# Four instead of three of every 14 columns of the PNA edge blocks picked by TensorE, and ten gathered by GpSimd

## The chip, the cores and the metric

The kernel runs on one core of a Trainium2 chip. The metric is the device time of one execution in microseconds (us). The time before is the median of three runs.

## The reference

Four graph networks run one after the other on 3125 nodes with 64 features and 100,000 edges that are sorted by their target `dst`. The change touches the second, PNA, which has four layers. What a layer computes up to its node work:

```python
def _pna_layer(h, src, dst, WM, bM, ...):
    msg = jnp.concatenate([h[src], h[dst]], axis=1) @ WM + bM
    deg = jax.ops.segment_sum(jnp.ones(src.shape[0], h.dtype), dst, num_segments=n)
    s = jax.ops.segment_sum(msg, dst, num_segments=n)
    mean_sq = jax.ops.segment_sum(msg * msg, dst, num_segments=n) / denom
    mx = jnp.where(has, jax.ops.segment_max(msg, dst, num_segments=n), 0.0)
    mn = jnp.where(has, jax.ops.segment_min(msg, dst, num_segments=n), 0.0)
    ...
```

Aggregates, degree scalers, two batch norms and a residual follow. The other networks are an attention layer (GAT) ahead of PNA, two relational attention layers (RGAT) and a relational convolution (RGCN) behind it.

## The kernel before

The edges are padded to 128 x 784: each partition holds 784 consecutive edges, and a "column" is one edge in every partition. A PNA layer first multiplies all nodes by both halves of `WM`. The half for the source goes into `pna_table` in HBM and stays in SBUF as `Y`; the half for the target stays as `Bn`. What remains per edge is to fetch the 64 numbers of its source node and to run them through a segmented maximum, minimum (as the maximum of the negated row), sum and sum of squares along each partition.

The 784 columns are taken in blocks of `SMALLB` = 14, two blocks (h = 0 and 1) to a pair, 28 pairs to a layer. Of a block's 14 columns, the first `OWN` = 11 are **gathered**: GpSimd (POOL) issues one indirect DMA per column from `pna_table` into one of two landing buffers, `landing[0]` in `qsel` and `landing[1]` in `XT` (`block_rows`, `fetch` at L486). The last `PICK` = 3 are **picked** by TensorE, six columns for a pair at once. Node number = 25 x partition + slot. For each of the T = 25 slots, VectorE (DVE) compares the numbers of the pair's 6 x 128 picked edges, less 25 x partition, with the slot: a one-hot matrix of 6 x 128 columns in bf16 (`one_hot`, L1043). TensorE multiplies it with the slot's row of the table, which is kept as three bf16 parts that add up to the f32 value (`parts` in `Z` and `QN`): per slot 6 columns x 3 parts = 18 matmuls of 128x128 by 128x64, per pair 450 (`pick_rows`, L677). A matmul with zeros opens and closes the sum in `psH` (L672, L680). The one-hots stand in a ring of five buffers, three in `qx` and two in `tab`.

The numbers of the picked edges come from `in_pna_near`: ScalarE (ACT) issues a DMA that spreads one pair's numbers over all partitions (`load_near`, L827) and subtracts the partition's first node (`next_near`, L833).

ScalarE makes the messages: it writes each row negated, plain and squared into `msgs` (L881 to L883), for gathered rows from the landing buffer, for picked rows from `psH`. Its order in a pair is: gathered rows of h = 0, the next pair's edge numbers, picked rows of h = 0, picked rows of h = 1 once DVE has left that half of `msgs`, gathered rows of h = 1 (`pair_messages`).

DVE runs the recurrence: for each of the 14 columns two instructions of 128x128, a maximum (L1392) and a sum (L1396), each on the result of the column before. In between it makes the one-hots for the **next** pair: two per column in the first five columns of h = 0, then one per column until all 25 are made, in the sixth column of h = 1. Eight columns without one-hots end the pair. The 25 one-hots for a layer's first pair are made before the loop, and two tensor operations on `Bn` follow them. A pair's last DVE instructions hand the block to SyncE (SP), which stores the rows (`runs`).

What holds whom: POOL fetches a block once ScalarE has emptied the landing buffer two blocks back (`rows_free`, L507); TensorE starts a pair's picking once ScalarE has read the last one's rows from `psH` (`picked_free`); DVE starts a block once its messages stand (`msgs_ready`, L1385), and makes a one-hot once TensorE has used the one five before it (`onehot_used`, L1042).

Of the kernel before, what the change touches and what calls it, by code (L numbers as in the profile page):

```python
# [21 lines left out]
P = 128  # L22
# [7 lines left out]
F = 64  # L30
# [5 lines left out]
GROUPS = [range(k, min(k + G, T)) for k in range(0, T, G)]  # L36
BIG_GROUPS = [range(k, min(k + 2 * G, T)) for k in range(0, T, 2 * G)]
FIFTH = T // 5
PICK = 3
OWN = SMALLB - PICK  # L40
GPICK = 7
RING = 5
# [52 lines left out]
def gnn(nc, t):  # L95
    ctx = ExitStack()
    with ctx:
        def sb(name, shape, dt=f32):
            return ctx.enter_context(nc.sbuf_tensor(name, shape, dt))
# [52 lines left out]
        tab = sb("tab", [P, 2, REL * (F + 4)])  # L152
# [10 lines left out]
        before_c = sb("before_c", [P, PNA_W])  # L163
# [75 lines left out]
        def dst_scores(qw):  # L239
            return qx[:, 0:2 * BIGB * qw].rearrange("p (h j w) -> p h j w", h=2, j=BIGB)  # L240

        wm_two = tab[:, :, :].rearrange("p k w -> p (k w)")[:, 2 * PICK * P:2 * PICK * P + 4 * F]
        wmix_two = onehot[:, :, :].rearrange("p j r -> p (j r)")[:, 0:2 * F]

        RW = REL * F + F
# [2 lines left out]
        spare = gath[:, :, :, :].rearrange("p h j w -> p (h j w)")  # L249
        PAIR = 2 * PICK * P  # L250
        near_src = spare[:, T * F:T * F + PAIR].bitcast(i32)
# [3 lines left out]
                for k in range(RING)]  # L255
# [3 lines left out]
        qsel_flat = qsel[:, :, :, :].rearrange("p j k r -> p (j k r)")  # L259
        nothing = qsel_flat[:, 0:PICK * F].bitcast(bf16)  # L260
        landing = [x[:, 0:OWN * F].rearrange("p (j f) -> p j f", j=OWN)
                   for x in (qsel_flat[:, PICK * F:], XT[:, :, :].rearrange("p k n -> p (k n)"))]

# [14 lines left out]
        psH = ctx.enter_context(nc.psum_tensor("psH", [P, 512], f32))  # L278
        picked = psH[:, 0:2 * PICK * F].rearrange("p (h x) -> p h x", h=2)

# [1318 lines left out]
```

How the kernel before makes its waits and increments, by code:

```python
    def add(self, ins):  # L54
        ins.then_inc(self.sem, 1)
        self.n += 1
# [2 lines left out]
    def wait(self, n=None):  # L59
        self.eng.wait_ge(self.sem, self.n if n is None else n)
# [284 lines left out]
        def meet(eng, who):  # L345
            eng.sem_inc(arrived, 1)
            eng.wait_ge(go[who], 1)
            eng.sem_clear(go[who])
# [1 line left out]
        def meet_sp(sp):  # L351
            sp.wait_ge(arrived, 4)
            sp.sem_clear(arrived)
            for s in stage_sems:
                sp.sem_clear(s)
            for s in go.values():
                sp.sem_inc(s, 1)
# [15 lines left out]
            def edge_pass(w, n, spread=None, qw=0, key=None):  # L373
                if spread is not None:
                    sv, qv = spread.rearrange("(p c) w -> p c w", p=P), dst_scores(qw)
                    sp.wait_ge(spread_out[key], 16 * T)
                    for h in range(2):
                        sp.dma_start(qv[:, h], sv[:, h * n:h * n + n, :]).then_inc(spread_in[h], 16)
                for h in range(2):
                    sp.sem_inc(runs_free[h], 1)
                rv = runs[w][0:EP, :].rearrange("(p c) w -> p c w", p=P)
                with sp.Fori(0, pairs(n) - 1) as b:
                    for h in range(2):
                        sp.wait_ge(block_done[h], b + 1)
                        sp.dma_start(rv[:, cols(b, h, n), :], run_rows(w, n)[:, h]).then_inc(runs_stored[h], 16)
                        if spread is not None:
                            sp.dma_start(qv[:, h], sv[:, cols(b + 1, h, n), :]).then_inc(spread_in[h], 16)
```

## Time and profile before

| | |
|---|---|
| median of 3 runs | 8297.11 us (8295.6 to 8301.09) |
| the profiled execution, its own time | 8316.29 us |
| its span, first to last instruction | 8314.5 us |
| mean granted TensorE clock | 0.705 of full speed |
| VectorE (DVE) busy | 5826.6 us (70%) |
| GpSimd (POOL) busy | 5530.6 us (67%) |
| TensorE matmuls (PE) busy | 3044.1 us (37%) |
| ScalarE (ACT) busy | 1077.4 us (13%) |

Busy time is the sum of an engine's instructions over the whole span and says nothing of which engine was waited for. That is read from the chain of work that ended last, which the profile follows backward from the last instruction, and from the engines' timelines in one stage. Gaps inside an engine's timeline carry the name of what ended them, as far as the semaphore events tell.

### The profile page before, as it was taken

Reading aid. Unit: us, or ns where it says so; the run is one execution under the profiler, and the core shown is the slowest. Engines: PE = TensorE matmul, PEld = TensorE weight load, DVE = VectorE, ACT = ScalarE, POOL = GpSimd, SP = SyncE. Lnnn points to the kernel's source line nnn. Section 1 sums busy time; section 2 is a strip of 40 time slices with the busy share of each in tenths; the row PEclk is TensorE's granted clock in tenths of the full one; section 3 lists DMA queues with packets and bytes.
Section 4 is the critical chain, followed back from the end, with each engine's and each line's share of the span. In section 5 each row is a group of like instructions: output and inputs, shape, how many; then the busy total and the mean of one; then the engine's idle time right before and its main releaser. Section 6 shows DMA issues by size and latency. Waiting matters only on the chain.

```text
span 8314.5 us, 183595 instructions
## 1 busy us (share of the span) xinstructions
PE 3044.1 (37%) x68209; PEld 2672.4 (32%) x68209; DVE 5826.6 (70%) x20147; ACT 1077.4 (13%) x2576; POOL 5530.6 (67%) x5711
## 2 busy tenths in 40 slices
PE   3766366655666556664666640000010000100000
PEld 3766355545555545553555530000000000000000
DVE  6877588886888778886888856777747777433232
ACT  0000022222222212221222210000000000000000
POOL 4677577763777547772777627777667777377776
PEclk9888788887888878887888875555555555555555
DMA  2233244441444324442444422222222222221121
GB/s 97 73 81 81 59 145 168 166 165 60 168 165 163 132 96 165 162 167 83 141 165 164 165 73 67 66 67 70 62 77 70 71 70 65 62 53 52 50 52 47
DMA packets 299211, 853.21 MB, mean 103 GB/s; under 512 B 121431, under 2 KB 122408, under 8 KB 269528
## 3 DMA queue, kind: packets, MB, share of 16 engines
q1 hardware_dynamic: 93976, 593.04, 18.1%
q0 software_dynamic: 184096, 199.72, 12.4%
q10 hardware_dynamic: 21024, 59.38, 2.2%
q14 instruction: 100, 0.82, 0.0%
q8 instruction: 15, 0.25, 0.0%
HBM read 289.31 MB, written 562.03 MB: 102 GB/s over the span
## 4 chain that ended last, share of the span: by engine, by line
POOL 35%; DVE 35%; issue 17%; PE 8%; DMA 3%; DVEq 1%; ACT 1%; SPq 0%; POOLq 0%; ACTq 0%
POOL gath L486 32%; DVE rows L1392 10%; DVE rows L1396 10%; DVE qx L1043 6%; PE psH L677 4%; DVE tab L1043 3%; PE psO L762 1%; POOL qsel L486 1%; POOL nodes L486 1%; DVEq L1042 1%; DMA gath<-rgcn_table,reli 1%; DVE msgs L1254 1%; DVE Z L961 1%; DMA rgat_table<-tab 1%; DVE fa L1013 1%
## 5 line engine op out<-in xcount | busy, mean ns | idle before, releaser
L486 POOL DMA_INDIRECT gath<-rgat_table,reli x1568 | 1499.8, 956 | 498.9 <-issue 498.9
L486 POOL DMA_INDIRECT qsel<-pna_table,srci x1232 | 1200.6, 974 | 772.9 <-issue 372.8
L677 PE MATMUL psH<-Z,qx 128*128 128x64 bf16 (+1 forms) x23100 | 1513.6, 204 | 346.0 <-DVE qx L1043 341.9
L677 PEld LDWEIGHTS psH<-Z,qx 128*128 128x128 bf16 x23100 | 1356.8, 105 | 484.1 <-DVE qx L1043 481.4
L486 POOL DMA_INDIRECT XT<-pna_table,srci x1232 | 1195.7, 971 | 375.5 <-issue 369.7
L1392 DVE SCALAR_TENSOR_TENSOR rows<-rows,negs_now,msgs 128x128 f32<-128x128 f32 x3136 | 1083.2, 345 | 158.2 <-ACT msgs L883 107.2
L677 PE MATMUL psH<-QN,qx 128*128 128x64 bf16 x10080 | 1162.4, 204 | 0.0
L677 PE MATMUL psH<-Z,tab 128*128 128x64 bf16 (+1 forms) x15400 | 995.1, 200 | 251.8 <-DVE tab L1043 249.8
L1396 DVE SCALAR_TENSOR_TENSOR rows<-rows,cont_now,msgs 128x128 f32<-128x128 f32 x3136 | 1081.9, 345 | 0.0
L677 PEld LDWEIGHTS psH<-QN,qx 128*128 128x128 bf16 x10080 | 994.0, 106 | 0.0
L677 PEld LDWEIGHTS psH<-Z,tab 128*128 128x128 bf16 x15400 | 871.1, 103 | 329.0 <-DVE tab L1043 328.0
L486 POOL DMA_INDIRECT gath<-rgcn_table,reli x784 | 750.6, 957 | 319.8 <-issue 242.0
L1043 DVE TENSOR_SCALAR qx<-gath 128x768 bf16<-128x768 bf16 x1680 | 669.8, 410 | 175.6 <-PE psH L677 10.0
L486 POOL DMA_INDIRECT gath<-gat_table,srci x588 | 585.3, 995 | 264.1 <-issue 178.6
L690 PE MATMUL psT<-ident,before_c 128*68 128x128 f32 (+1 forms) x3 | 1.3, 443 | 2073.6 <-DVEq L982 2073.6
L677 PE MATMUL psH<-QN,tab 128*128 128x64 bf16 x6720 | 738.8, 199 | 0.0
L1054 DVE TENSOR_TENSOR_SCAN rows<-decay,rows,msgs 128x28 f32<-128x28 f32 x3808 | 683.7, 261 | 8.2 <-DVE msgs L961 0.3
L690 PEld LDWEIGHTS psT<-ident,before_c 128*68 128x68 f32 (+1 forms) x3 | 0.4, 149 | 2074.2 <-DVEq L982 2074.2
L677 PEld LDWEIGHTS psH<-QN,tab 128*128 128x128 bf16 x6720 | 634.5, 102 | 0.1
L1043 DVE TENSOR_SCALAR tab<-gath 128x768 bf16<-128x768 bf16 x1120 | 444.4, 405 | 113.2 <-PE psH L677 5.1
L961 DVE TENSOR_TENSOR msgs<-gath,extra_now 128x896 f32<-128x896 f32 x56 | 62.1, 1109 | 634.8 <-DMA gath<-rgcn_table,reli 634.8
L781 PE MATMUL psT<-ident,rows 128*64 128x128 f32 x1 | 0.4, 420 | 1011.7 <-DVEq L982 1011.7
(319 smaller groups left out, 7003.3 us busy)
## 6 DMA issues: line engine op xcount, KB each, us to landing
runs<-rows SPq DMA_DIRECT2D x224, 1792.0 KB
runs<-rows SPq DMA_DIRECT2D x56, 1008.0 KB
gath<-in_pna_near ACTq DMA_DIRECT2D x116, 384.0 KB
runs<-rows SPq DMA_DIRECT2D x28, 924.0 KB
qx<-rgat_spread SPq DMA_DIRECT2D x56, 448.0 KB, 5.4
gath<-rgat_table,reli POOLq DMA_INDIRECT x1568, 2.5
runs<-rows SPq DMA_DIRECT2D x56, 448.0 KB
qsel<-pna_table,srci POOLq DMA_INDIRECT x1232
```

What stands on the lines that cost most here:

```text
L486: pool.indirect_dma_start(dst, None, table, bass.IndirectOffsetOnAxis(ap=idx, axis=0), **({} if bound is None else dict(bounds_check=bound ...
L677: last = nc.tensor.matmul(psH[:, c * w:(c + 1) * w], hots[s % RING][:, c * P:(c + 1) * P], part[:, s, :], start=False, stop=False)
L690: nc.tensor.transpose(psT[0][0:a.A, 0:P], before_c[:, 0:a.A], ident[:, :])
L762: nc.tensor.matmul(psO[k % 2][:, 0:3 * F], XT[:, k % 2, i * P:(i + 1) * P], wu[:, i, :, :].rearrange("p g n -> p (g n)"), start=(i == 0), ...
L961: st.do(V.tensor_tensor(out, a, b, op))
L1013: st.do(V.tensor_reduce(fa[:, :], of.rearrange("p t f -> p f t"), AX.X, ALU.add))
L1042: dve.wait_ge(onehot_used, u * T + s + 1)
L1043: V.tensor_scalar(hots[s % RING], of, float(s), None, ALU.is_equal).then_inc(onehot_ready, 1)
L1054: return V.tensor_tensor_scan(out, data0, data1, initial, op0, op1)
L1254: st.add(V.tensor_tensor(oh_q[:, h], iota_e, bc(q_now[:, :].unsqueeze(1), [P, P, BIGB]), ALU.is_equal))
L1392: st.add(V.scalar_tensor_tensor(rv[:, h, j, 0:2 * F], before[:, 0:2 * F], negs_now[:, h * n + j:h * n + j + 1], mv[:, h, j, 0:2 * F], ALU. ...
L1396: st.add(V.scalar_tensor_tensor(rv[:, h, j, 2 * F:], before[:, 2 * F:], cont_now[:, h * n + j:h * n + j + 1], mv[:, h, j, F:], ALU.mult, A ...
```

## The change

`PICK` goes from 3 to 4, and with it `OWN` from 11 to 10. A pair then has 8 picked columns and 20 gathered ones. A one-hot has 1024 columns, a slot 24 matmuls, a pair 600. The zero matmul covers all 512 columns of `psH`. All of these follow from the two constants, in the PNA stage alone: `GPICK` of the GAT stage stays 7.

The ring's last two buffers now fill `tab` up to column 1024, where `wm_two`, the two halves of `WM` for the product that opens a layer, stood from column 768. `wm_two` moves to `before_c`, which PNA doesn't use otherwise.

```diff
-PICK = 3
+PICK = 4
 OWN = SMALLB - PICK
...
-        wm_two = tab[:, :, :].rearrange("p k w -> p (k w)")[:, 2 * PICK * P:2 * PICK * P + 4 * F]
+        wm_two = before_c[:, 0:4 * F]
```

No instruction changes its place. What changes is their sizes and, on POOL and TensorE, their number. On DVE, the head of a pair in the PNA loop: `negs_now`, `cont_now` and `msgs` are the recurrence's masks and messages, `gath` holds the edge numbers. Before:

```order
L1392 SCALAR_TENSOR_TENSOR rows<-rows,negs_now,msgs 128x128
L1396 SCALAR_TENSOR_TENSOR rows<-rows,cont_now,msgs 128x128
L1042 ISA
L1043 TENSOR_SCALAR qx<-gath 128x768
L1042 REGISTER_ALU
L1043 TENSOR_SCALAR qx<-gath 128x768
L1392 SCALAR_TENSOR_TENSOR rows<-rows,negs_now,msgs 128x128
L1396 SCALAR_TENSOR_TENSOR rows<-rows,cont_now,msgs 128x128
```

And now:

```order
L1392 SCALAR_TENSOR_TENSOR rows<-rows,negs_now,msgs 128x128
L1396 SCALAR_TENSOR_TENSOR rows<-rows,cont_now,msgs 128x128
L1042 ISA
L1043 TENSOR_SCALAR qx<-gath 128x1024
L1042 REGISTER_ALU
L1043 TENSOR_SCALAR qx<-gath 128x1024
L1392 SCALAR_TENSOR_TENSOR rows<-rows,negs_now,msgs 128x128
L1396 SCALAR_TENSOR_TENSOR rows<-rows,cont_now,msgs 128x128
```

The recurrences and the waits stand as they stood, and each one-hot between them is a third wider.

On ScalarE, in the middle of a pair: the next pair's edge numbers, their load, and the picked rows of h = 0.

```order
 L832 ISA
-L833 ACTIVATE gath<-gath,first_node 128x768
+L833 ACTIVATE gath<-gath,first_node 128x1024
 L834 REGISTER_ALU
 L827 ISA
-L827 DMA gath<-in_pna_near 128x768
-L881 ACTIVATE msgs<-psH 128x3x64
-L882 ACTIVATE msgs<-psH 128x3x64
-L883 ACTIVATE msgs<-psH 128x3x64
+L827 DMA gath<-in_pna_near 128x1024
+L881 ACTIVATE msgs<-psH 128x4x64
+L882 ACTIVATE msgs<-psH 128x4x64
+L883 ACTIVATE msgs<-psH 128x4x64
```

The picked trios grow from 3 to 4 columns, and the gathered trios around them shrink from 11 to 10.

## Rows read from the trace of the kernel before

**Rows 1.** The page: busy time of each engine; the chain by line.
```profile
PE 3044.1 (37%) x68209; PEld 2672.4 (32%) x68209; DVE 5826.6 (70%) x20147; ACT 1077.4 (13%) x2576; POOL 5530.6 (67%) x5711
...
POOL gath L486 32%; DVE rows L1392 10%; DVE rows L1396 10%; DVE qx L1043 6%; PE psH L677 4%; DVE tab L1043 3%; PE psO L762 1%; POOL qsel L486 1%; POOL nodes L486 1%; DVEq L1042 1%; DMA gath<-rgcn_table,reli 1%; DVE msgs L1254 1%; DVE Z L961 1%; DMA rgat_table<-tab 1%; DVE fa L1013 1%
```

**Rows 2.** Windows: length, then PE, PEld, DVE, ACT, POOL busy, clock, DMA, GB/s.
```profile
1058.30:1839.60 781.30, 492.72 (x12204) 431.54 (x12204) 676.05 (x2188) 196.21 (x458) 581.23 (x601) 0.86 0.46 163
2030.70:2816.60 785.90, 494.55 (x12204) 435.03 (x12204) 680.62 (x2187) 196.43 (x459) 581.78 (x601) 0.86 0.46 162
3007.10:3795.50 788.40, 497.39 (x12204) 437.79 (x12204) 683.18 (x2187) 196.55 (x459) 582.41 (x601) 0.85 0.46 162
3985.50:4775.70 790.20, 492.09 (x12203) 431.15 (x12203) 684.54 (x2187) 195.61 (x455) 581.02 (x601) 0.86 0.46 161
```

**Rows 3.** POOL's groups, first PNA loop: busy, mean ns | idle before, releasers.
```profile
L486 POOL DMA_INDIRECT XT<-pna_table,srci x304 | 293.8, 966 | 92.7 <-issue 90.5 <-ACTq L896 2.1
L486 POOL DMA_INDIRECT qsel<-pna_table,srci x297 | 287.5, 968 | 98.1 <-issue 92.1 <-ACTq L896 6.1
```

**Rows 4.** DVE's timeline in one pair: start us, us, operation [idle before <-releaser].
```profile
1407.86 0.34 DVE L1392 SCALAR_TENSOR_TENSOR rows<-rows,negs_now,msgs 128x128 f32<-128x128 f32 x1
...
1409.13 0.35 DVE L1392 SCALAR_TENSOR_TENSOR rows<-rows,negs_now,msgs 128x128 f32<-128x128 f32 x1
...
1413.70 0.36 DVE L1043 TENSOR_SCALAR qx<-gath 128x768 bf16<-128x768 bf16 x1
...
1414.71 0.36 DVE L1043 TENSOR_SCALAR qx<-gath 128x768 bf16<-128x768 bf16 x1
...
1415.72 0.61 DVE L1043 TENSOR_SCALAR qx<-gath 128x768 bf16<-128x768 bf16 x1
...
1416.97 0.61 DVE L1043 TENSOR_SCALAR tab<-gath 128x768 bf16<-128x768 bf16 x1
...
1436.07 0.35 DVE L1392 SCALAR_TENSOR_TENSOR rows<-rows,negs_now,msgs 128x128 f32<-128x128 f32 x1 [1.07 <-ACT msgs L883]
```

**Rows 5.** ScalarE's timeline at the end of that pair.
```profile
1432.05 0.34 ACT L883 ACTIVATE msgs<-psH 128x192 f32<-128x192 f32 x1
1435.26 0.33 ACT L881 ACTIVATE msgs<-psH 128x192 f32<-128x192 f32 x1 [2.87 <-DVEq L69]
```

**Rows 6.** POOL's timeline beside the two long one-hots.
```profile
1415.18 0.96 POOL L486 DMA_INDIRECT qsel<-pna_table,srci  x1 [0.31 <-issue]
1416.45 0.95 POOL L486 DMA_INDIRECT qsel<-pna_table,srci  x1 [0.30 <-issue]
```

**Rows 7.** The page: the one-hots of 768 columns, busy, mean ns | idle before.
```profile
L1043 DVE TENSOR_SCALAR qx<-gath 128x768 bf16<-128x768 bf16 x1680 | 669.8, 410 | 175.6 <-PE psH L677 10.0
...
L1043 DVE TENSOR_SCALAR tab<-gath 128x768 bf16<-128x768 bf16 x1120 | 444.4, 405 | 113.2 <-PE psH L677 5.1
```

**Rows 8.** Groups by form, DVE, 209.5 to 225.4 us: one-hots of 896 columns.
```profile
L1043 DVE TENSOR_SCALAR qx<-qsel 128x896 bf16<-128x896 bf16 x15 | 5.7, 393 | 4.0 <-PE psH L677 4.0
```

**Rows 9.** TensorE's timeline: every third matmul, at the low and at the full clock.
```profile
1410.17 0.24 PE L677 MATMUL psH<-QN,qx 128*128 128x64 bf16 x1
...
1410.33 0.24 PE L677 MATMUL psH<-QN,qx 128*128 128x64 bf16 x1
...
1412.88 0.19 PE L677 MATMUL psH<-QN,qx 128*128 128x64 bf16 x1
...
1412.97 0.19 PE L677 MATMUL psH<-QN,qx 128*128 128x64 bf16 x1
```

**Rows 10.** The window of that pair's first 6 us, columns as in rows 2.
```profile
1406.50:1412.50 6.00, 5.33 (x92) 4.94 (x93) 5.36 (x19) 2.36 (x5) 4.59 (x5) 0.50 0.84 333
```

**Rows 11.** DVE's timeline ahead of the first loop: first and last one-hot, first recurrence.
```profile
1040.51 1.13 DVE L1043 TENSOR_SCALAR qx<-gath 128x768 bf16<-128x768 bf16 x3 [0.41 <-DVEq L1363]
...
1053.19 0.36 DVE L1043 TENSOR_SCALAR tab<-gath 128x768 bf16<-128x768 bf16 x1 [0.15 <-PE psH L677]
...
1058.34 0.35 DVE L1392 SCALAR_TENSOR_TENSOR rows<-rows,negs_now,msgs 128x128 f32<-128x128 f32 x1 [0.68 <-ACT msgs L882]
```

## The prediction, made blind

> **What bounds the kernel now.** I read the page first [rows 1]. VectorE (DVE) is busy 70% of the span and GpSimd (POOL) 67%, so the page alone could make either the bound. The chain of work that ended last, split by line, separates them: POOL's share of it is line L486 with `gath` (32%), the gathers of the later attention and relation stages, which the change does not touch; the PNA gathers (`qsel`) hold 1%. The PNA recurrences L1392 and L1396 hold 10% each and the one-hot line L1043 holds 6% and 3%. So in the PNA loops the chain runs on DVE.
>
> Then the four PNA loops by window, each from the first recurrence of pair 0 to the first recurrence of pair 27 [rows 2]: 781.3, 785.9, 788.4 and 790.2 us. Each holds 27 pairs of blocks that make one-hots, 108 in all, and 3145.8 us / 108 = 29.13 us a pair. POOL is busy 581 us of 781, and POOL's groups in the first loop [rows 3] show where the rest goes: nearly all idle time is "issue", 0.30 us in front of each of 601 gathers. So a gather costs (581.3 + 182.6) / 601 = 1.27 us, and 22 of them 28.0 us. That is only 1.1 us less than a pair: POOL is a close second. It is nevertheless the one that waits (ACTq L896, 8.2 us in this loop: ScalarE had not yet emptied a landing buffer).
>
> The timeline of DVE inside one pair [rows 4] shows an engine without a real wait. An iteration with two one-hots takes 1.27 us (L1392 at 1407.86 to L1392 at 1409.13), one with a single one-hot 1.01 us (1413.70 to 1414.71). Only the turn of the loop shows a gap, 1.07 us in front of 1436.07. The row names ScalarE's L883 as releaser. I read it otherwise: what DVE waits for there (`msgs_ready`, 16b+8) is complete before the previous pair ends, and the trio that starts at 1435.26 [rows 5] is the other half's, which itself starts only after DVE's last recurrence. DVE spends the gap on its own semaphores, step reset and branch.
>
> **One-hots and collisions.** The last thing to see is the duration of a one-hot. Undisturbed it is 0.36 us; at 1415.72 and 1416.97 it is 0.61 us [rows 4]. Beside them POOL's gathers start at 1415.18 and 1416.45 [rows 6]: the stretched ones start 0.5 us into a gather, pair after pair, because a stretched iteration (1.25 us) has just POOL's beat (1.27 us). Over all 2800 the mean is (1680 x 410 + 1120 x 405) / 2800 = 408 ns [rows 7], so collisions cost 48 ns each on average, 25 x 0.048 = 1.2 us a pair.
>
> **The change, part by part.**
>
> *Gathers, 22 to 20 a pair.* POOL saves 2 x 1.27 = 2.54 us a pair, 112 pairs, 284 us of POOL time. On the path: 0. What hides it is DVE's 29.13 us, and POOL already waited. POOL's pair falls to 25.4 us and it waits longer for ScalarE. Were DVE not the bound, this would be the gain (a rival below).
>
> *One-hots, 768 to 1024 columns.* No row has 1024 columns. The nearest are the GAT stage's with 896: 393 ns, in a stretch without collisions [rows 8], against 360 ns with 768. So 128 columns cost 33 ns, 256 cost 66 ns, and 25 one-hots 1.65 us a pair. They are issued by the bound engine and nothing covers them: 108 x 1.65 = 178 us. The low end would be no cost at all, if extra columns rode in the fixed part of the instruction; the step from 768 to 896 excludes that. The high end is proportional, 0.36 x 256/768 = 0.12 us each, or 324 us; the same step speaks against it. I take 66 ns, the nearest row.
>
> *Collisions.* A one-hot in flight longer is met more often: from start to next start it holds DVE about 0.27 us, then 0.34, a factor 1.24. Gathers come less often: 22 in 29.1 us, then 20 in 30.8, a factor 0.86. The product is 1.07, so I leave the 1.2 us a pair unchanged and cost the difference at 0. Bounds: all of it gone, -1.2 us a pair (-130 us); doubled, +130 us.
>
> The stretch of the one-hot beside a gather is what the row shows, 0.25 us. The Trainium skill, "SBUF — State Buffer", section "SBUF: two separate sides", says that VectorE in a two-port mode and GpSimd hold a shared port pair exclusively, and whoever comes second waits until the other's whole instruction has ended. By that rule the present kernel would lose far more than it does, and the sum would come out at 8359 us instead; that is the third rival below.
>
> *Matmuls, 450 to 600 a pair.* Three take 0.16 us when the granted clock is 0.50 (1.2 GHz; 1410.17 to 1410.33) and 0.09 us at 2.4 GHz (1412.88 to 1412.97) [rows 9]. A one-hot feeds 18 of them now, 0.96 or 0.54 us; then 24, 1.28 or 0.72 us. DVE makes one per 1.08 us over most of the pair, so at 2.4 GHz TensorE keeps up. At the start it does not: TensorE has had nothing to do during the eight iterations without one-hots that end a pair, the first 6 us run at clock 0.50 [rows 10], and DVE makes two one-hots per 1.41 us there. The ring holds five, so the tenth one-hot needs the fifth step done, 1.2 + 5 x 1.28 = 7.6 us after the pair's start at the low clock throughout, against DVE's own 6.8 us (four iterations of 1.41, and 1.1 in the fifth). With the clock rising after 6 us the fifth step ends near 6.8 us. So the wait lies between 0 and 0.8 us a pair; I take 0.08 us, 8 us in all, because the rise usually comes in time.
>
> *The first unit of each layer.* Its 25 one-hots are made before the loop, 12.7 us from 1040.51 to 1053.19 [rows 11], 24 steps of 0.53 us, and that is TensorE's time for 18 matmuls: DVE waits for the ring there. With 24 each of the 20 steps behind the ring's start costs 6 x 0.029 = 0.17 us more, 3.5 us, and a little more at the low clock: 4 us a layer, 16 us. The two tensor operations and the recurrence at 1058.34 [rows 11] queue behind it on DVE. The gathers of the first block are off the path there, and there is one fewer.
>
> *ScalarE.* Picked rows 192 to 256 columns, gathered ones 704 to 640, near copy 768 to 1024 columns, its load 384 to 512 KB once a pair. ScalarE is busy 196 us of 781 [rows 2], and the trio that DVE does need at the turn ends at 1432.39, 3.7 us before the recurrence at 1436.07 [rows 4, 5]. Cost 0; if my reading of the 1.07 us gap is wrong, three activations with 64 columns more (a tenth of a microsecond each at the most) add 0.3 us a pair, 32 us. The moved buffers (`wm_two` to `before_c`, the ring, `nothing`) change addresses only, and one small memset grows: 0.
>
> **Sum.** 178 + 0 + 8 + 16 + 0 = +202 us. The profiled execution took 8316.29 us (span 8314.5) and would become 8518; the median of the three runs shown is 19 us lower, 8297.11, and the forecast is given on it: **8499 us**, 2.4% slower. A measurement of this kernel tells some 0.2% (17 us) from no change.
>
> **Rivals.**
> 1. *Collisions thin out.* POOL now pauses several microseconds a pair, and a DVE iteration of 1.08 us (or 1.33 stretched) no longer matches POOL's 1.27 us beat. For it: the lock of beats in [rows 4, 6]. Against: longer one-hots. All gone: 202 - 130 = +72, 8369 us. Chance 0.10.
> 2. *Collisions double, or the ring waits grow to 0.8 us and more a pair.* For it: a stretched iteration now outlasts POOL's beat by 0.06 us and so stays in the bad phase for some iterations. +130: 8629 us. Chance 0.15.
> 3. *A whole-instruction lock.* A one-hot that meets a gather would wait half of 0.97 us, 25 x 0.74 x 0.48 = 8.9 us a pair at POOL's busy share of 0.74; with 20 gathers in 31 us the share is 0.63, which gives 1.3 us a pair back, -140 us: 8359 us. The 1.2 us that the means show speaks against it. Chance 0.03. It is the mechanism of the SBUF page of the Trainium skill.
> 4. *TensorE becomes the bound.* If its clock stayed at 1.2 GHz, 600 matmuls take 32 us, with start and end 34.5 us a pair: +5.4 x 108 = +580, 8880 us. Against: mean clock 0.85 to 0.86 in the loops [rows 2], and a denser feed now. Chance 0.03.
> 5. *The other side: gathers set the beat after all.* If the landing of rows, not DVE, closed each block, the pair would lose up to 2.54 us: -284, 8013 us. It decides if DVE waits at L1385 for more than the 1.65 us that the one-hots add. Chance 0.03: the trace has DVE without such a wait in steady pairs.
> 6. *Nothing moves*, the columns hidden and the gathers too: 8297 us. Chance 0.02.
>
> **Numbers.** The forecast has 0.64: its own range is 8435 to 8590 (collisions half or one and a half times the present, ring 0 to 0.4 us). Slower by over 0.2%: 0.64 + 0.10 + 0.15 + 0.03 + 0.03 = 0.95; faster 0.03; within 0.2% 0.02. The range 8405 to 8610 takes in the forecast's own and the nearer parts of rivals 1 and 2.
>
> **What would show each step.** One-hots of 1024 columns at 425 ns undisturbed. A pair of 30.9 us. POOL idle before gathers for ScalarE, 4 us and more a pair. Waits of L1043 for TensorE in the loop under 0.1 us a pair, all at the ninth and tenth one-hot. The first unit 16.5 us long. It is wrong if DVE's gap at the turn of the loop grows, if the mean one-hot lies far from 475 ns, or if pairs end up below 29.5 us.

## The result, and the profile after

The changed kernel takes **8505.03 us** (median of four runs, 8499.73 to 8514.06), the kernel before 8297.18 us (four runs): a ratio of 1.0251 [1.0233, 1.0269], 2.5% slower. The profiled execution took 8514.06 us with a span of 8512.1, against 8316.29 and 8314.5 before.

The page of the changed kernel, the busy times and the chain by line:

```profile
PE 3484.9 (41%) x85009; PEld 3120.6 (37%) x85009; DVE 6012.6 (71%) x20147; ACT 1098.2 (13%) x2576; POOL 5451.2 (64%) x5487
...
POOL gath L486 32%; DVE rows L1392 10%; DVE rows L1396 9%; PE psH L677 7%; DVE qx L1043 6%; DVE tab L1043 4%; PE psO L762 1%; POOL nodes L486 1%; DVEq L1042 1%; DVE msgs L1254 1%; DVE Z L961 1%; DMA rgat_table<-tab 1%; PE psT L755 1%; DVE fa L1013 1%; DMA gath<-rgcn_table,reli 0%
```

Against [rows 1], DVE has 186 us more of work and POOL 79 us less. The PNA gathers have left the chain, and the matmuls of the picking (L677) hold 7% of it instead of 4%. The four PNA loops by window, columns as in [rows 2]:

```profile
1057.00:1890.70 833.70, 598.06 (x16254) 536.07 (x16254) 728.73 (x2187) 201.21 (x459) 556.04 (x544) 0.89 0.42 155
2084.10:2914.40 830.30, 602.50 (x16254) 543.98 (x16254) 724.13 (x2191) 201.71 (x462) 557.34 (x543) 0.89 0.43 155
3108.30:3937.00 828.70, 602.52 (x16254) 544.38 (x16254) 723.24 (x2188) 201.07 (x459) 556.94 (x544) 0.89 0.43 156
4131.80:4960.00 828.20, 606.39 (x16254) 549.36 (x16254) 722.36 (x2187) 200.71 (x458) 553.68 (x543) 0.89 0.42 156
```

From first recurrence to first recurrence the 108 pairs take 3320.0 us, 30.74 us each, where they took 29.13. That is 174 of the 198 us. The stretches between the loops hold the first units and grew by 11.6 us in sum; up to the first loop it is 1.3 us less. The last 13 us are in the relational stages behind PNA, which both kernels run alike: from the last recurrence to the end it takes 3520.5 and 3533.6 us in these two executions, and between 3512.8 and 3544.4 us over all the profiled executions below, so 13 us there tell nothing.

The one-hots and the gathers on the page (columns as in [rows 7]):

```profile
L486 POOL DMA_INDIRECT qsel<-pna_table,srci x1120 | 1129.0, 1008 | 1050.7 <-ACTq L896 385.9
...
L486 POOL DMA_INDIRECT XT<-pna_table,srci x1120 | 1174.9, 1049 | 364.9 <-issue 363.7
...
L1392 DVE SCALAR_TENSOR_TENSOR rows<-rows,negs_now,msgs 128x128 f32<-128x128 f32 x3136 | 1083.5, 346 | 156.4 <-ACT msgs L882 112.9
...
L1043 DVE TENSOR_SCALAR qx<-gath 128x1024 bf16<-128x1024 bf16 x1680 | 773.3, 471 | 179.2 <-PE psH L677 14.2
...
L1043 DVE TENSOR_SCALAR tab<-gath 128x1024 bf16<-128x1024 bf16 x1120 | 517.0, 469 | 119.7 <-PE psH L677 11.6
```

A one-hot takes 471 or 469 ns on average instead of 410 or 405. The idle time in front of it hardly moved (175.6 to 179.2 and 113.2 to 119.7 us), so DVE pays in duration, not in waiting. A gather takes longer than in [rows 3], though there are fewer. Single rows on DVE inside a pair:

```profile
1716.48 0.68 DVE L1043 TENSOR_SCALAR qx<-gath 128x1024 bf16<-128x1024 bf16 x1
...
1717.81 0.43 DVE L1043 TENSOR_SCALAR qx<-gath 128x1024 bf16<-128x1024 bf16 x1
...
1718.88 0.43 DVE L1043 TENSOR_SCALAR tab<-gath 128x1024 bf16<-128x1024 bf16 x1
```

and on POOL around them:

```profile
1715.88 1.03 POOL L486 DMA_INDIRECT XT<-pna_table,srci  x1 [0.30 <-issue]
1717.22 1.14 POOL L486 DMA_INDIRECT XT<-pna_table,srci  x1 [0.30 <-issue]
...
1722.58 1.03 POOL L486 DMA_INDIRECT XT<-pna_table,srci  x1 [0.30 <-issue]
1728.00 1.12 POOL L486 DMA_INDIRECT qsel<-pna_table,srci  x1 [4.39 <-ACTq L896]
```

The long one-hot starts 0.60 us into a gather, where those of [rows 4, 6] started 0.54 and 0.52 us into theirs. The one at 1717.81 starts at the same point, 0.59 us into the next gather, and takes its 0.43 us; there the gather is the long one, 1.14 us. The one at 1718.88 starts 0.22 us into this gather:

```profile
1718.66 0.94 POOL L486 DMA_INDIRECT XT<-pna_table,srci  x1 [0.30 <-issue]
```

Here neither is longer than usual. Later POOL waits 4.39 us for ScalarE to empty a landing buffer: its spare time is real, and nothing uses it.

### The profile page after: what moved, and what is told of

The parts are those of the page before. It is cut to its first block, busy times and chain, and to the rows that moved or that the text cites. A ratio compares the mean times of both kernels' runs of the same rounds, so it can differ in the third digit from the quotient of the medians.

```text
span 8512.1 us, 216971 instructions
## 1 busy us (share of the span) xinstructions
PE 3484.9 (41%) x85009; PEld 3120.6 (37%) x85009; DVE 6012.6 (71%) x20147; ACT 1098.2 (13%) x2576; POOL 5451.2 (64%) x5487
## 4 chain that ended last, share of the span: by engine, by line
DVE 35%; POOL 33%; issue 16%; PE 11%; DMA 3%; DVEq 1%; ACT 1%; SPq 0%; POOLq 0%; ACTq 0%
POOL gath L486 32%; DVE rows L1392 10%; DVE rows L1396 9%; PE psH L677 7%; DVE qx L1043 6%; DVE tab L1043 4%; PE psO L762 1%; POOL nodes L486 1%; DVEq L1042 1%; DVE msgs L1254 1%; DVE Z L961 1%; DMA rgat_table<-tab 1%; PE psT L755 1%; DVE fa L1013 1%; DMA gath<-rgcn_table,reli 0%
## 5 line engine op out<-in xcount | busy, mean ns | idle before, releaser
L677 PE MATMUL psH<-Z,qx 128*128 128x64 bf16 (+1 forms) x29820 | 1800.7, 202 | 197.2 <-DVE qx L1043 195.7
L486 POOL DMA_INDIRECT qsel<-pna_table,srci x1120 | 1129.0, 1008 | 1050.7 <-ACTq L896 385.9
L677 PEld LDWEIGHTS psH<-Z,qx 128*128 128x128 bf16 x29820 | 1660.0, 104 | 333.1 <-DVE qx L1043 332.0
L677 PE MATMUL psH<-QN,qx 128*128 128x64 bf16 x13440 | 1457.1, 202 | 0.0
L677 PEld LDWEIGHTS psH<-QN,qx 128*128 128x128 bf16 x13440 | 1294.5, 104 | 0.0
L677 PE MATMUL psH<-Z,tab 128*128 128x64 bf16 (+1 forms) x19880 | 1147.8, 196 | 150.0 <-DVE tab L1043 147.4
L677 PEld LDWEIGHTS psH<-Z,tab 128*128 128x128 bf16 x19880 | 1029.3, 100 | 218.8 <-DVE tab L1043 215.7
L1043 DVE TENSOR_SCALAR qx<-gath 128x1024 bf16<-128x1024 bf16 x1680 | 773.3, 471 | 179.2 <-PE psH L677 14.2
L677 PE MATMUL psH<-QN,tab 128*128 128x64 bf16 x8960 | 896.1, 195 | 0.0
L677 PEld LDWEIGHTS psH<-QN,tab 128*128 128x128 bf16 x8960 | 807.2, 99 | 0.0
L1043 DVE TENSOR_SCALAR tab<-gath 128x1024 bf16<-128x1024 bf16 x1120 | 517.0, 469 | 119.7 <-PE psH L677 11.6
```

What stands on the lines that cost most here:

```text
L486: pool.indirect_dma_start(dst, None, table, bass.IndirectOffsetOnAxis(ap=idx, axis=0), **({} if bound is None else dict(bounds_check=bound ...
L677: last = nc.tensor.matmul(psH[:, c * w:(c + 1) * w], hots[s % RING][:, c * P:(c + 1) * P], part[:, s, :], start=False, stop=False)
L1043: V.tensor_scalar(hots[s % RING], of, float(s), None, ALU.is_equal).then_inc(onehot_ready, 1)
```

## The experiments

The first theory (A) was that of the forecast: DVE's one-hots set the loop, and what counts is their width. The rivals were that the collisions with gathers (B) or TensorE's matmuls and their ring (C) carried a share of the loss. "A pair" below is the mean distance of the 108 pairs' first recurrences in the profiled execution, "stretched" the one-hots of a pair over 0.12 us longer than an undisturbed one. Ratios are to the kernel before, on the same chip. It took 8305.36 us beside the experiments on the width, with ten gathers and with two picked columns, 8324.58 us beside those with 18 matmuls, with one gather and without any step wait, and 8308.99 us beside the rest, so a time in microseconds is to be read against these.

### The width alone

```diff
-        wm_two = tab[:, :, :].rearrange("p k w -> p (k w)")[:, 2 * PICK * P:2 * PICK * P + 4 * F]
+        wm_two = before_c[:, 0:4 * F]
+        WIDE = 1024
-        near = spare[:, T * F + PAIR:T * F + PAIR + PAIR // 2].bitcast(bf16)
+        near = spare[:, T * F + PAIR:T * F + PAIR + WIDE // 2].bitcast(bf16)
```

(and the ring likewise; eleven gathers and 18 matmuls a slot stay)

> Only the width: 11 gathers, 3 picked columns and 18 matmuls per slot as before, but every one-hot has 1024 columns (the last 256 compare zeros that nobody reads). Theory (DVE bounds the PNA loop and pays each column of a one-hot): 108 pairs x 25 x 0.066 us = 178 us slower than before, 8475 us, up to 30 us more if the wider one-hots meet more of the unreduced gathers. Rival (gathers or matmuls set the pair): near 8297 us, since neither was touched.

Measured: 8487.69 us, 1.0219 [1.0202, 1.0236], a pair 30.78 us, 5.04 stretched (before: 4.57). The width alone gives the changed kernel's pair, 30.74 us. It also shows what lengthened the gathers, since their number is the same here. POOL's groups in the stretch of the first loop, eleven gathers a block:

```profile
L487 POOL DMA_INDIRECT XT<-pna_table,srci x303 | 312.3, 1031 | 92.3 <-issue 92.0 <-ACTq L897 0.3
L487 POOL DMA_INDIRECT qsel<-pna_table,srci x297 | 302.1, 1017 | 111.4 <-issue 90.2 <-ACTq L897 21.1
```

966 and 968 ns in [rows 3] became 1031 and 1017. So wider one-hots slow the gathers as well.

### The width undone, the matmuls kept

```diff
+        HOT = 6 * P
+        narrow = [x[:, 0:HOT] for x in ring]
-                    one_hot(ring, near, 0, s)
+                    one_hot(narrow, near[:, 0:HOT], 0, s)
```

(the changed kernel; columns 6 and 7 are picked with the one-hots of 4 and 5, so their rows are not the reference's)

> The changed kernel without the width: ten gathers, 24 matmuls per slot, but one-hots of 768 columns (the last two of a pair's eight picked columns use the one-hots of two others, so that their rows are those of other nodes). Theory: the 178 us are gone, what is left is the longer first unit (13 us) and a little ring waiting: 8310 us, 8290 to 8330 by collisions. Rival (the 24 matmuls cost the time): stays near 8500 us. Rival (fewer gathers are worth something by themselves): below 8280 us.

Measured: 8343.75 us, 1.0045 [1.0028, 1.0062]; a pair 29.29 us, 3.64 stretched. Ring waits appear at the eighth to tenth one-hot: the idle time in front of a pair's one-hots is 2.80 us, where the kernel before has 2.51. That is 0.29 us a pair or 31 us in all, and the first unit stays at 16.0 us. The time is 38 us over the kernel before and 14 us above the expected range: the matmuls cost something once the one-hots no longer hide them. In the changed kernel, with 2.54 us, the one-hots hide all but 0.03 us of it.

### The changed kernel with 18 matmuls

```diff
-                        for c in range(n):
+                        for c in range(6 if w == F else n):
```

(two picked columns of each pair are not computed)

> The changed kernel without the matmuls of a pair's seventh and eighth picked column (their rows are zeros): 18 matmuls per slot, everything else as changed. Theory: only the first unit of each layer is TensorE's, 3.2 us shorter each: 13 us faster than the changed kernel, 8492 us. Rival (TensorE's 150 more matmuls a pair carry a good part of the loss): 60 us faster and more.

Measured: 8519.28 us, 1.0232 [1.0214, 1.025], a pair 30.87 us. By the ratios that is 0.2% under the changed kernel, and the intervals overlap; the trace shows the first unit back at 12.4 us and the pair no shorter. It has 5.67 stretched one-hots a pair against 4.95; without what the stretching adds, the pairs are 29.55 and 29.60 us. So (C) holds for the 12 us by which the first units grew and for next to nothing in the loops. The chain by line had suggested more. Here is its path through the changed kernel from 1397 us on:

```profile
1397.72 0.44 DVE qx L1043
1398.16 0.05 issue
1398.21 8.25 PE psH L677 x240
1406.46 0.01 issue
1406.47 0.68 DVE qx L1043
```

It leaves DVE at the pair's first one-hot, runs 8.25 us through TensorE (ten one-hots by 24 matmuls) and comes back at the one-hot at 1406.47. But that is the pair's twelfth, and its buffer is free once the seventh is used. TensorE's last matmul for the seventh is this one, which ends at 1404.35:

```profile
1404.16 0.19 PE L677 MATMUL psH<-QN,qx 128*128 128x64 bf16 x1
```

So the buffer had been free for 2.1 us. The chain put the start down to the last matmul that had ended before it, that of the tenth one-hot, and DVE waited for none: this part of TensorE's share is no path at all.

### Fewer gathers, nothing else

```diff
-                for j in range(own):
+                for j in range(own if b_first(b) or n != SMALLB or table is not pna_table else 10):
```

(before, from the second pair on ten of the eleven gathers of a block; the last row of a block is stale. A second kernel has 1 in place of 10.)

> The kernel before, with one gather per block left out from the second pair on (the eleventh row of a block is then an old one). Theory: DVE bounds, so only collisions can answer: 8297 us, from 8270 to 8310. Rival (gathers set the beat): 2 x 1.27 us x 108 pairs = 274 us faster, or the 1.1 us a pair by which POOL stands closest: at most 119 us faster, 8180 us.

> The kernel before with a single gather per block from the second pair on (ten rows of a block are old ones). It prices all collisions of one-hots with gathers. Theory: they cost what the stretched one-hots show, 4.6 of 25 a pair by 0.21 us each, so 28.16 us a pair instead of 29.13: 105 us faster, 8200 us. Rival (gathers set the beat somewhere): more than 130 us faster. Rival (collisions are only a change of where DVE waits): no change.

Measured: with ten 8294.26 us, 0.9987 [0.9978, 0.9997], a pair 28.95 us, 3.81 stretched; with one 8232.38 us, 0.9892 [0.9875, 0.9908], a pair 28.17 us, 0.68 stretched. Both pairs follow from the collisions: (4.57 - 3.81) x 0.25 = 0.19 us and (4.57 - 0.68) x 0.25 = 0.97 us less than 29.13. Ten of eleven gathers gone are worth what their collisions were worth and no more. That fits (A), with (B) as a small second term.

### Two picked columns

```diff
-PICK = 3
+PICK = 2
```

> The other direction: two columns picked, twelve gathered. DVE would need 29.13 - 1.65 = 27.5 us a pair, POOL 24 x 1.27 = 30.5 us. Theory: POOL becomes the bound, 30.5 us a pair, 108 x 1.4 = 150 us slower than before and about 10 us back in the first unit: 8440 us. Rival (POOL not close to binding): DVE's pace, 178 us faster, 8120 us.

Measured: 8468.56 us, 1.0194 [1.0177, 1.0211]; a pair 30.20 us, no collisions. Its chain by line, and DVE's first recurrence:

```profile
POOL gath L486 32%; POOL XT L486 11%; POOL qsel L486 11%; DMA XT<-pna_table,srci 3%; DMA qsel<-pna_table,srci 3%; ACT msgs L882 2%; ACT msgs L883 2%; PE psO L762 1%; POOL nodes L486 1%; DMA gath<-rgcn_table,reli 1%; DVE msgs L1254 1%; DVE Z L961 1%; PE psT L755 1%; DMA rgat_table<-tab 1%; DVE fa L1013 1%
...
L1392 DVE SCALAR_TENSOR_TENSOR rows<-rows,negs_now,msgs 128x128 f32<-128x128 f32 x3136 | 1088.5, 347 | 605.8 <-ACT msgs L881 506.5
```

DVE has left the chain and waits 506.5 us for messages, which wait for rows: 24 gathers x 1.26 us = 30.2 us, the pair. So three was the balance point: one fewer and POOL bounds, one more and DVE pays for its width. The loss is 163 us where 143 were expected, and its parts differ from the expected ones. The pairs are shorter (30.2 against 30.5 us) and give 116 us. The last pair of each layer, which makes no one-hots and is not among the 108, was not counted: it takes 26.5 us instead of 18.3, 33 us in all.

### DVE without its step wait

If DVE is the bound, its wait for its own last recurrence before a one-hot should be a gain, and with a lighter DVE four picked columns should beat three.

```diff
-                            st.wait()
```

(in the kernel before, then in the changed one)

> The kernel before (3 picked, 11 gathered), without the wait of DVE for its own sum recurrence at the end of every column: the next column's two recurrences wait for their own predecessors only, as their own waits already say. A column shortens from 0.65 to about 0.54 us, one with a one-hot from 1.01 to about 0.82. DVE alone would need some 24.5 us a pair. Theory: then POOL is the bound, 22 gathers of 1.27 us or 28.0 us a pair: 110 to 130 us faster than before, 8185 us. Rival (POOL's 28.0 us were not a bound): 450 us faster.

> The same edit on the changed kernel (4 picked, 10 gathered). DVE alone some 26.1 us a pair, POOL 20 gathers of 1.27 to 1.33 us or 25.4 to 26.6 us. Theory: with DVE lightened the gathers are the bound, and the same change that cost 208 us is now a gain: 26.3 to 27.3 us a pair, 8050 to 8120 us, some 100 us below the three-picked kernel with this edit. Rival (TensorE's matmuls at the low clock fill the ring and hold DVE): 28 us a pair and more, no gain over the three-picked kernel.

Measured: **8616.32 us**, 1.0354 [1.0336, 1.0371] with three picked, 8490.65 us, 1.0195 [1.0178, 1.0212] with four. The first expectation failed by 430 us and in sign. The page of the kernel with three picked:

```profile
POOL gath L486 32%; POOL qsel L486 16%; POOL XT L486 13%; DMA qsel<-pna_table,srci 2%; PE psO L762 1%; POOL nodes L486 1%; DVE msgs L1254 1%; DVE Z L961 1%; DMA rgat_table<-tab 1%; DVE fa L1013 1%; PE psT L755 0%; DMA runs<-rows 0%; PE psO L642 0%; DMA gath<-rgcn_table,reli 0%; PE psO L764 0%
...
L486 POOL DMA_INDIRECT qsel<-pna_table,srci x1232 | 1464.9, 1189 | 724.6 <-issue 373.3
...
L1392 DVE SCALAR_TENSOR_TENSOR rows<-rows,negs_now,msgs 128x128 f32<-128x128 f32 x3136 | 1075.3, 343 | 987.8 <-ACT msgs L881 893.2
...
L1043 DVE TENSOR_SCALAR qx<-gath 128x768 bf16<-128x768 bf16 x1680 | 633.7, 387 | 11.7 <-PE psH L677 9.8
```

The idle time in front of the one-hots did go (175.6 to 11.7 us), and DVE then waits 893.2 us for messages instead. Gathers average 1.13 us, and 22 x (1.13 + 0.30) = 31.5 us is the pair, 31.43. POOL in one stretch:

```profile
1427.26 1.19 POOL L486 DMA_INDIRECT qsel<-pna_table,srci  x1 [0.30 <-issue]
1428.75 3.90 POOL L486 DMA_INDIRECT qsel<-pna_table,srci  x1 [0.30 <-issue]
1432.95 0.94 POOL L486 DMA_INDIRECT qsel<-pna_table,srci  x1 [0.30 <-issue]
```

and DVE beside it, the first and the last of the 16 recurrences of the columns without one-hots, which start every 0.26 us with no gap:

```profile
1427.54 0.35 DVE L1392 SCALAR_TENSOR_TENSOR rows<-rows,negs_now,msgs 128x128 f32<-128x128 f32 x1
...
1431.48 0.34 DVE L1396 SCALAR_TENSOR_TENSOR rows<-rows,cont_now,msgs 128x128 f32<-128x128 f32 x1
```

The gather ends at 1432.65, 0.83 us after the last recurrence's end, not much less than a whole gather. So an unbroken run of recurrences seems to hold a gather off; with the step wait, DVE pauses once a column and the gathers go through in 0.94 us. This gather is the longest of the loops, not a typical one: the held gathers of the 108 pairs have a median of 2.32 us.

With POOL as the bound the change has the other sign, 8616 to 8491 us. That much of the idea held. The absolute time did not: it is 370 us above the expected range, since gathers average 1.213 us and 20 x (1.213 + 0.30) = 30.3 us is that kernel's pair.

### The step wait left out in one place at a time

The next theory was that gaps matter only where recurrences follow each other bare. Three kernels:

```diff
-                            st.wait()
+                            if h:
+                                st.wait()
```

(the changed kernel: none in the first block of a pair)

> Four picked columns, and DVE's wait at the end of a column left out in the 14 columns of h = 0 only, which all carry one-hots. The first kernels without that wait had gathers of 3.9 us beside DVE's unbroken run of recurrences in the eight columns without one-hots. Theory (a run of recurrences without a gap keeps a gather from finishing): here no gather is over 1.5 us in the loops, DVE needs 30.74 - 2.7 = 28.0 us a pair and POOL 20 x 1.4 = 28.0 us, the pair lasts 28.2 us: 8205 us against 8300, the first version below both kernels. Rival (any denser DVE slows all gathers alike): pairs of 29.5 us and more, 8340 us.

```diff
-                            st.wait()
+                            if not one_hots or s < T:
+                                st.wait()
```

(the kernel before: none in the bare columns)

> The kernel before, with that wait left out only in the eight columns without one-hots. DVE alone would gain 8 x 0.11 = 0.9 us a pair. Theory (starved gathers): one gather of 3.9 us beside each run, POOL 22 x 1.27 + 2.9 = 30.9 us a pair: slower than before by 100 to 190 us. Rival (no starving, DVE bounds): 90 us faster.

```diff
-                            st.wait()
+                            if not one_hots or s >= T:
+                                st.wait()
```

(the changed kernel: none in the columns with one-hots)

> As e9, but the wait is left out in all 20 columns that carry one-hots and kept in the eight bare ones. DVE alone 26.9 us a pair. Theory: POOL is the bound with 20 gathers of 1.4 to 1.45 us, 28 to 29 us a pair: 8190 to 8270 us, no better than e9 by more than 15 us. Rival (DVE still bounds): 27 us a pair, 8080 us.

Measured: 8236.97 us, 0.9916 [0.9901, 0.9931] for the first; 8379.68 us, 1.0086 [1.0066, 1.0106] for the second; 8229.55 us, 0.9908 [0.9893, 0.9922] for the third. The wait taken out in the bare columns alone makes the kernel slower: a pair 29.46 us, and once in each pair a gather like these of POOL:

```profile
1407.26 2.31 POOL L486 DMA_INDIRECT XT<-pna_table,srci  x1 [0.30 <-issue]
...
1437.75 2.32 POOL L486 DMA_INDIRECT XT<-pna_table,srci  x1 [0.30 <-issue]
...
1466.99 2.32 POOL L486 DMA_INDIRECT XT<-pna_table,srci  x1 [0.30 <-issue]
```

The last recurrence of the run beside the first of them is this one:

```profile
1408.42 0.34 DVE L1396 SCALAR_TENSOR_TENSOR rows<-rows,cont_now,msgs 128x128 f32<-128x128 f32 x1
```

It ends at 1408.76, and the gather at 1409.57. So it is in every pair of this kernel and of the two without any step wait, 324 in all: one gather is in flight when the run ends, and it ends 0.81 to 0.83 us after the last recurrence, however early in the run it started. Its length follows from its start alone, 2.05 to 3.34 us here, with a median of 2.58. That is the expected sign at less than the expected size (71 us, not 100 to 190), as the expectation had taken the longest gather, 3.90 us, for the rule. All gathers average 1.04 us, and 22 x 1.34 = 29.5 us is the pair.

Kept in the bare columns and taken out in the others, the wait makes four picked columns faster than the kernel before. The bound is then POOL again: gathers of 1.11 us, 20 x 1.41 = 28.2 us against a pair of 28.12. With the wait left out in h = 0 alone it is 20 x 1.40 = 28.0 us against 27.96, but the expectation that no gather would take over 1.5 us failed: 39 in the loops do, up to 2.09 us. In the third kernel the gathers that run beside one-hots take 1.16 us and those beside the bare columns 0.97. Its page tells them apart by landing buffer only:

```profile
L486 POOL DMA_INDIRECT qsel<-pna_table,srci x1120 | 1340.5, 1197 | 694.7 <-DMA pna_table<-Y 354.5
...
L486 POOL DMA_INDIRECT XT<-pna_table,srci x1120 | 1147.8, 1025 | 341.3 <-issue 341.0
```

### Three picked columns, one-hots in another rhythm

Rival (B) said that collisions come from a match of beats. A one-hot per column and a stretch of 0.25 us make a DVE iteration as long as POOL's; two one-hots in every second column do not.

```diff
-                            for _ in range((2 if j < 5 and not h else 1) if one_hots and s < T else 0):
+                            for _ in range(min(T - s, 2 if j % 2 == 0 or (j == 1 and not h) else 0) if one_hots else 0):
```

> The kernel before with all waits, but with the one-hots in twos, in every second column (and in the second column of h = 0), which spares the gap in front of seven single ones: DVE 29.13 - 0.6 = 28.5 us a pair, POOL 28.0. Theory: 8240 us, 65 us faster, 8200 to 8280 by collisions. Rival (TensorE is fed later and ends too late for ScalarE): no gain.

Measured: 8233.18 us, 0.9907 [0.9893, 0.9922]; a pair 28.30 us, and 0.49 stretched one-hots instead of 4.57. The chain by line and the groups of DVE:

```profile
POOL gath L486 33%; POOL qsel L486 15%; POOL XT L486 14%; PE psO L762 1%; POOL nodes L486 1%; DMA gath<-rgcn_table,reli 1%; DVE msgs L1254 1%; DVE Z L961 1%; DMA rgat_table<-tab 1%; DVE msgs L961 1%; DVE fa L1013 1%; PE psT L755 1%; PE psO L642 0%; DMA runs<-rows 0%; PE psO L764 0%
...
L1392 DVE SCALAR_TENSOR_TENSOR rows<-rows,negs_now,msgs 128x128 f32<-128x128 f32 x3136 | 1091.2, 348 | 291.6 <-ACT msgs L881 167.6
...
L1043 DVE TENSOR_SCALAR qx<-gath 128x768 bf16<-128x768 bf16 x1680 | 572.2, 368 | 121.1 <-PE psH L677 8.2
```

The same instructions in another order: the one-hots in `qx` average 368 ns instead of 410, and the chain now runs on POOL, 22 x 1.285 = 28.3 us. Two things were taken off DVE at once, the collisions (4.1 x 0.25 = 1.0 us a pair) and idle time in front of one-hots (2.51 to 1.64 us, as the second of two has none). The pair fell by only 0.83 us, since POOL bounds it, so how much each is worth alone is not shown. Of the kernels run that compute what the reference does, this one and the two with four picked columns and the wait left out in part are the fastest, 0.8 to 0.9% under the kernel before and not to be told from each other. Four picked columns in this rhythm, where DVE and POOL would be lighter at once, were not tried.

## Why the prediction was right or wrong

**The bound.** The forecast put DVE's own instructions as the bound of the loops, with POOL 1.1 us behind. It stands: of two kernels that give POOL less to do and DVE nothing more, one gained 11 us and one 92, both by their collisions; and the kernels that relieved DVE met POOL at once.

**The width.** Forecast 66 ns a one-hot, 178 us. Undisturbed one-hots went from 0.360 to 0.427 us, 67 ns, and the loops grew by 174 us. The experiment with the width alone gave a ratio of 1.0219, some 182 us. Over 2700 one-hots 67 ns are 181 us; collisions gave 11 us back and the ring took 3, which makes the loops' 174. The price of 33 ns for 128 columns, read from the GAT stage [rows 8], carried over.

**Collisions.** Forecast unchanged, 1.2 us a pair. The means give (471 - 427) = 44 ns each where it was 48, 1.1 us a pair; 4.95 stretched of 25 against 4.57. The product of the two factors came out near enough, and neither thinning nor doubling happened (rivals 1 and 2).
**The matmuls in the loop.** Forecast 0.08 us a pair, 8 us. The idle time in front of a pair's one-hots grew by 0.03 us, 3 us in all: an over-sized term. The place was right, the ninth and tenth one-hot. The kernel with narrow one-hots loses 0.29 us at the eighth to tenth, so it is the longer one-hots that cover most of it.

**The first units.** Forecast 4 us a layer, 16 us, and a length of 16.5 us. Measured 15.8, 15.9, 15.8 and 16.2 against 12.7, 12.8, 12.6 and 13.6, so 12 us in all. That it is TensorE's time is shown by the 18 matmuls, which bring it back to 12.4. The added wait sits in front of single one-hots, here the fourth from last and the last, in rows 0.70 to 0.75 us apart:

```profile
1049.64 0.43 DVE L1043 TENSOR_SCALAR qx<-gath 128x1024 bf16<-128x1024 bf16 x1 [0.27 <-PE psH L677]
...
1051.84 0.43 DVE L1043 TENSOR_SCALAR tab<-gath 128x1024 bf16<-128x1024 bf16 x1 [0.32 <-PE psH L677]
```

**The gathers.** Forecast off the path: right. Their size was wrong: POOL's pair was to fall to 25.4 us, and it is 20 x 1.325 = 26.5 us in the first loop (556.0 us busy and 164.6 us of issue over 544 gathers), because the wider one-hots slowed each gather by 0.05 us. Its wait for ScalarE is 385.9 us / 108 = 3.6 us a pair, not "4 us and more". This missed step cost nothing here. Gathers that VectorE lengthens are also what made the two experiments without any step wait miss by 431 and 370 us.

**The gap at the turn.** It was read as DVE's own. DVE's timeline at one turn of the changed kernel:

```profile
1705.57 0.35 DVE L1396 SCALAR_TENSOR_TENSOR rows<-rows,cont_now,msgs 128x128 f32<-128x128 f32 x1
1706.98 0.35 DVE L1392 SCALAR_TENSOR_TENSOR rows<-rows,negs_now,msgs 128x128 f32<-128x128 f32 x1 [1.07 <-ACT msgs L882]
```

and ScalarE's:

```profile
1706.17 0.38 ACT L881 ACTIVATE msgs<-psH 128x256 f32<-128x256 f32 x1 [2.51 <-DVEq L69]
1706.45 0.38 ACT L882 ACTIVATE msgs<-psH 128x256 f32<-128x256 f32 x1
1706.71 0.39 ACT L883 ACTIVATE msgs<-psH 128x256 f32<-128x256 f32 x1
```

The trio's last activation ends at 1707.10, after DVE has begun, so DVE cannot have waited for the trio. The activations grew from 0.34 to 0.38 us and the gap stayed at 1.07: the releaser that the row names (L883 before, L882 now) is only the last one to fall into the gap.

**The sum.** +202 forecast, +208 by the medians. The loops (174 against 186) and the first units (12 against 16) came out 16 us lower than forecast, and what fills the difference is the 13 us of a tail that the change does not touch and the scatter between runs. So part of the closeness of 8499 to 8505.03 is luck.

## What to carry to other kernels

Where two engines bound a loop within a few per cent of each other, moving work from the second to the first costs its full price on the first and returns nothing: price it by the time of one instruction on the bound engine, and look first for what makes that engine lighter without adding to the other (here the same one-hots in another rhythm, 0.9%). A share of the chain is not a cost: TensorE's went from 4% to 7%, but where its path was followed the buffer had been free for 2.1 us, and in the loops its matmuls cost 0.03 us a pair. Count which instruction a wait really needs before you believe the chain. Before a small wait on VectorE is removed, ask which engine lives in the gap: here indirect DMAs that GpSimd issues got through only because of such gaps.

## What was not expected of the hardware

- **An unbroken run of recurrences holds a gather off.** Sixteen VectorE instructions of 128x128 f32 that start every 0.26 us kept an indirect DMA on GpSimd at 2.02 to 4.60 us instead of 0.94, and in all 324 cases it ended 0.81 to 0.83 us after the last of the sixteen. A pause of 0.03 us once every two instructions is enough to prevent it: with it, no gather in the loops of either kernel takes over 1.26 us. Each of the recurrences reads two operands in SBUF, and the Trainium skill, "SBUF — State Buffer", section "SBUF: two separate sides", says that such an instruction and a GpSimd instruction that reads SBUF exclude each other on the shared port pair. The held gathers agree with that as far as they go; that it is this port was not shown.
- **One-hots and gathers collide in a narrow phase, and either may lose.** In the four loops every stretched one-hot starts 0.5 to 0.75 us into a gather and 0.33 to 0.43 us ahead of its end, in both kernels, and takes 0.15 to 0.26 us longer, mostly 0.25; one-hots that start elsewhere take their own time. Of those that start 0.5 to 0.7 us into a gather in the changed kernel, some 60% are stretched; beside the others the gather is long, 1.14 us on average. So one engine seems to hold the other for a part of an instruction and not for the whole; which part of a gather it is stays open. Gathers went from 0.97 to 1.03 us with wider one-hots (their number unchanged), to 1.11 without DVE's step waits in the columns with one-hots, and to 1.13 and 1.21 (three and four picked) without any, the held ones included.
- **The rhythm decides the number of collisions.** 4.57 a pair with one one-hot per column, 0.49 with two in every second column, 0.02 with one-hots of 512 columns and 12 gathers. That POOL is the bound is not what lowers it: without any step wait POOL bounds as well, and 4.44 a pair are stretched.
